# Moving scatters, shared items, weight buffers and sums between an expert layer and the attention chain behind it

**Profile.** How to read it: one execution, slowest core, us unless ns; L and a number is a source line. 1 busy time by engine, 2 the same in 40 slices (tenths; PEclk the granted TensorE clock), 3 DMA queues, 4 the chain that set the end, 5 groups by cost and what they waited for, 6 DMA issues and landing times. The chain is left out here.

```text
span 1036.0 us, 14639 instructions
## 1 busy us (share of the span) xinstructions
PE 901.0 (87%) x4735; PEld 701.0 (68%) x4735; DVE 569.4 (55%) x1078; ACT 334.7 (32%) x604; POOL 417.2 (40%) x328
## 2 busy tenths in 40 slices
PE   1999999698699999999949978798379798999996
PEld 1889988696466666666838966777268655656654
DVE  5578788457544434442468978577777541222221
ACT  2244343322033333343324535444144321112211
POOL 2478676003158888784322221450260006032232
PEclk9999999796799999998969989899579788999999
DMA  7411210008734534654621010100000294222210
GB/s 254 168 44 50 81 43 1 1 1 324 291 70 85 87 72 76 152 85 93 202 73 55 1 36 1 37 1 1 11 1 1 68 428 163 57 41 42 40 29 11
DMA packets 38433, 84.81 MB, mean 82 GB/s; under 512 B 9709, under 2 KB 27501, under 8 KB 35726
## 3 DMA queue, kind: packets, MB, share of 16 engines
q1 hardware_dynamic: 22190, 64.63, 17.9%
q0 software_dynamic: 16176, 19.31, 11.2%
HBM read 71.23 MB, written 20.68 MB: 89 GB/s over the span
## 5 line engine op out<-in xcount | busy, mean ns | idle before, releaser
L2455 PE MATMUL ffn_GU<-ffn_W,ffn_XTB 128*128 x252 | 91.3, 485 | 3.4 <-DVE ffn_XTB L2363 2.7
L1939 PE MATMUL ffn_GU<-ffn_W,ffn_XTB 128*128 x184 | 85.0, 605 | 0.0
L1760 POOL DMA_INDIRECT out_x<-ffn_YB,ffn_XB x23 | 35.8, 1557 | 119.7 <-DVE ffn_YB L1888 117.7
L2165 POOL DMA_INDIRECT kept_MARKED<-scratch_rows,kept_IDX x63 | 62.3, 989 | 52.4 <-DMA scratch_rows<-ffn_WEIGHT 32.9
L2347 DVE TENSOR_TENSOR ffn_GB<-ffn_GU,ffn_BIAS 128x352 f32<-128x352 f32 x63 | 33.1, 525 | 89.2 <-PE ffn_GU L2455 72.6
L2455 PEld LDWEIGHTS ffn_GU<-ffn_W,ffn_XTB 128*128 128x128 f32 x252 | 43.7, 191 | 36.3 <-issue 22.2
L1966 PE MATMUL ffn_DN<-ffn_W,ffn_HT 128*128 (+1 forms) x248 | 60.7, 389 | 5.7 <-issue 4.9
L2486 PE MATMUL ffn_DN<-ffn_W,ffn_HT 96*128 x252 | 64.9, 380 | 0.0
L2203 ACT ACTIVATE ffn_HG<-ffn_GB 128x176 f32<-128x176 f32 x63 | 22.0, 350 | 116.9 <-DVE ffn_GB L2347 93.9
L383 POOL TENSOR_TENSOR attn_RP<-attn_RP,attn_RS 128x512 f32<-128x512 f32 x32 | 40.7, 1292 | 44.5 <-DVE attn_RS L501 44.5
L1877 DVE COPY ffn_XTB<-ffn_XP 128x256 f32<-128x256 f32 x23 | 9.8, 425 | 86.8 <-PE ffn_XP L1948 86.8
(11 more groups left out here) (497 smaller groups left out, 2476.4 us busy)
## 6 DMA issues: line engine op xcount, KB each, us to landing
ffn_W<-in_f_w SPq DMA_DIRECT2D x9, 1536.0 KB, 6.6
ffn_W<-in_f_w SPq DMA_DIRECT2D x16, 608.0 KB, 17.5
attn_W<-in_L_pairs SPq DMA_DIRECT2D x8, 1088.0 KB, 4.9
scratch_rows<-in_rows_empty SPq DMA_DIRECT2D x1, 2967.0 KB, 14.3
ffn_XB<-scratch_rows SPq DMA_DIRECT2D x23, 129.0 KB, 2.1
ffn_BIAS<-in_f_bias SPq DMA_DIRECT2D x1, 2816.0 KB, 16.7
kept_STAGE<-in_f_w SPq DMA_DIRECT2D x1, 2048.0 KB, 8.8
kept_STAGE<-in_L_pairs SPq DMA_DIRECT2D x2, 768.0 KB, 5.6
```

The costliest lines, as they stand in the source:

```text
L1760: pool.indirect_dma_start(out[:, :], bass.IndirectOffsetOnAxis(ap=XB[:, i % NB, D:D + 1].bitcast(I32), axis=0), YB[:, i % 3, :], None, bou ...
L1939: last = pe.matmul(GU[:, m, :], x, weights(e, k * 2 * HID3 + m * HID3, HID3), start=k == 0, stop=k == KD - 1)
L2165: pool.indirect_dma_start(XB[:, i % NB, :], None, DR["rows0"][:, :], bass.IndirectOffsetOnAxis(ap=IDX[:, i:i + 1], axis=0)).then_inc(rows_ ...
L2455: last = pe.matmul(GU[:, n % 2, 0:2 * HID], XTB[:, i % 2, k * P:(k + 1) * P], flat[:, bass.ds(e * WIDTH0 + k * 2 * HID, 2 * HID)], start=k ...
```

**Starting point.**

- median of 3 runs: 1038.11 us (1037.35 to 1041.6)
- the profiled execution's own time: 1037.82 us
- its span: 1036.0 us
- mean granted TensorE clock: 0.922
- PE busy: 901.0 us, 87%
- DVE, POOL, ACT busy: 569.4, 417.2, 334.7 us
- end of the expert layer (first matmul of the chain): 485.11 us
- last scatter in the chain starts; GpSimd adds the sums from: 511.17; 519.53 us
- first score matmul of the next attention: 540.63 us

**Computes.**

```python
x = x + tanh(g_xattn[0]) * L0_xattn(layernorm(x), ctx)
x = x + tanh(g_ffn[0]) * L0_ffn(layernorm(x))          # the expert layer
x = x + tanh(g_xattn[1]) * L1_xattn(layernorm(x), ctx) # its weights are folded in the "chain"
...
def L0_ffn(x):      # E = 16 experts, hidden 176, top 6, one shared expert of hidden 352
    probs = softmax(x @ gate_w.T); _, idx = top_k(probs + gate_b, 6)
    cw = einsum('tk,tke->te', take_along_axis(probs, idx, 1), one_hot(idx, E))
    for e in range(E):
        y += cw[:, e] * ((silu(x @ w1[e].T + b1[e]) * (x @ w3[e].T + b3[e])) @ w2[e].T + b2[e])
    z = silu(x @ ws1.T + bs1) * (x @ ws3.T + bs3) @ ws2.T + bs2
    return y + z
def L1_xattn(x, ctx):   # 16 heads
    q_r = einsum('bshq,hqr->bhsr', einsum('bshk,hkq->bshq', x @ Wq.T, w_kc_q), W_qr)
    k_r = einsum('bld,hdr->bhlr', rope(ctx), W_kr)
    attn = softmax(einsum('bhsr,bhlr->bhsl', q_r, k_r))
    return einsum('bhsl,bld->bhsd', attn, rope(ctx)) @ w_kc_kv @ Wo.T
```

**Patch.** The shared items after the first three are placed evenly, so that the last one follows the last tile. GpSimd issues 60 scatters in the expert layer, one in each step of its loop, and three are left over (before: 55, none in every eighth step, eight left over). The routing's scratch lies in a buffer NEXT that takes the chain's first weights once the routing is done; WB is gone, and the chain's other weight buffer is STAGE. In the chain the sync queue asks for the last round's weights after the sums. GpSimd adds the two sums to each other and to X; VectorE measures tiles 0 to 3 in the third round and 4 to 7 in the fourth, where it also normalises the first half of X. The transposes go to the PSUM banks of PB instead of GB. `measure` is a BATCH_NORM_STATS2 and a BATCH_NORM_AGGREGATE of one tile on VectorE.

```diff
@@ norm
-            return dict(..., ready=xt_ready, xn_ready=xn_ready, ...)
+            return dict(..., ready=xt_ready, std_ready=std_ready, xn_ready=xn_ready, ...)
@@ latent_chain
-                WB = sbuf(ctx, "WB", [P, 2, F_END])
-                nrm = norm(ctx, "a1", [GB[:, j, :] for j in range(4)])
+                nrm = norm(ctx, "a1", [PB[:, j, :] for j in range(4)], 1)
@@ latent_chain, sync
-                        for g in range(ROUNDS):
-                            for c, rows, cols in SECTIONS if g > 0 else ():
+                        def weights(g):
+                            for c, rows, cols in SECTIONS:
                                 if g >= 2:
                                     sp.wait_ge((kr_ps, bt_ps, y_ps)[c], g - 1)
                                 sp.dma_start(W2[g % 2][0:rows, :, cols], A["L1_pairs"][...]).then_inc(w_in[c][g % 2], 16)
+
+                        weights(1)
+                        weights(2)
                         for i in range(2):
                             sp.wait_ge(sums_done[i], 16 * ((TILES0 + 1 - i) // 2))
                         ...
                                 sp.dma_start(dst[:, tiles, :], DR[src]...).then_inc(taken[half], 16)
+                        weights(3)
@@ latent_chain, gpsimd
                             pool.tensor_tensor(XN[:, t, :], SUM[:, t, :], XN[:, t, :], ALU.add).then_inc(whole, 1)
+                            pool.wait_ge(whole, t + 1)
+                            pool.tensor_tensor(X[:, t, :], X[:, t, :], XN[:, t, :], ALU.add).then_inc(added, 1)
@@ latent_chain, scalar
+                            if g == ROUNDS - 1:
+                                early_root(act, measured, rooted)
@@ latent_chain, vector
+                        def gauge(t):
+                            dve.wait_ge(added, t + 1)
+                            measure(dve, stats, t).then_inc(measured, 1)
+
+                        def normalise(h):
+                            tiles = slice(T // 2 * h, T // 2 * (h + 1))
+                            dve.wait_ge(nrm["std_ready"] if h else rooted, 1)
+                            dve.reciprocal(RSTD[:, tiles], STD[:, tiles]).then_inc(inverted, 1)
+                            dve.wait_ge(inverted, h + 1)
+                            for t in range(T // 2 * h, T // 2 * (h + 1)):
+                                dve.tensor_scalar(XN[:, t, :], X[:, t, :], MOM[:, t, 0:1], RSTD[:, t:t + 1],
+                                                  ALU.subtract, ALU.mult).then_inc(nrm["xn_ready"], 1)
 ...
                             dve.tensor_copy(AF[...], PB[:, 0, 0:4 * R]...).then_inc(a_sb, 1)
+                            if last:
+                                gauge(4)
 ...
                             dve.tensor_copy(BT[...], PB[:, 2, :]).then_inc(bt_sb, 1)
+                            if last:
+                                gauge(5)
                             dve.wait_ge(y_hi, g + 1)
                             dve.tensor_tensor(y_part(g, 1), PB[:, 3, :], ...).then_inc(y_lo, 1)
+                            if last:
+                                gauge(6)
+                                gauge(7)
                             for h in range(4):
                                 dve.wait_ge(g_hi, 4 * g + h + 1)
                                 dve.tensor_tensor(g_part(g, h, 1), g_bank(h), ...).then_inc(g_lo, 1)
-                        for t in range(T):
-                            dve.wait_ge(whole, t + 1)
-                            dve.tensor_tensor(X[:, t, :], X[:, t, :], XN[:, t, :], ALU.add).then_inc(added, 1)
-                            dve.wait_ge(added, t + 1)
-                            measure(dve, stats, t).then_inc(measured, 1)
-                        nrm["vector"](dve)
+                                if g == ROUNDS - 2 and h >= 2:
+                                    gauge(2 * h - 4)
+                                    gauge(2 * h - 3)
+                                if last and h == 1:
+                                    normalise(0)
+                        normalise(1)
                         nrm["vector_low"](dve)
@@ latent_chain, tensor
-                        pe.wait_ge(g_lo, 4 * ROUNDS)
+                        pe.wait_ge(y_lo, ROUNDS)
                         nrm["tensor"](pe)
@@ routed_many
-            IN_STAGE = 55
-            EARLY, EVERY = 3, 8
+            IN_STAGE = 60
+            EARLY = 3
+            LATE = T - EARLY
 ...
-                if (i + 1) % EVERY == 0 and EARLY + i // EVERY < T:
-                    ORDER.append(("shared", EARLY + i // EVERY))
+                if (i + 1) * LATE // NT > i * LATE // NT:
+                    ORDER.append(("shared", EARLY + i * LATE // NT))
 ...
-                PR = sbuf(ctx, "PR", [P, 4, T, E])
+                PLACESB = NEXT[:, 0:1024].bitcast(BF16).rearrange("p (a e) -> p a e", e=E)
+                PR = NEXT[:, 2944:3456].rearrange("p (a t e) -> p a t e", a=4, t=T)
 ...
@@ routed_many, sync
-                        sp.wait_ge(shared_added, T)
+                        sp.wait_ge(idx_ready, 1)
+                        sp.wait_ge(y_ready, 8)
                         for rows, cols in (...):
-                            sp.dma_start(STAGE..., A["L1_pairs"][0:2, ...]).then_inc(stage_in, 16)
+                            sp.dma_start(NEXT..., A["L1_pairs"][0:2, ...]).then_inc(stage_in, 16)
@@ routed_many, gpsimd
                         for i in range(NT):
                             if i + AHEAD < NT:
                                 gather(i + AHEAD)
-                            if i % 8 < 7 and added < IN_STAGE:
+                            if added < IN_STAGE:
                                 pool.wait_ge(y_ready, added + 1)
                                 scatter(pool, added)
                                 added += 1
@@ routed_many, tensor
                         turn_h(ITEMS - 1)
-                        down(ITEMS - 2, owner[NT - 2])
-                        down(ITEMS - 1, owner[NT - 1])
+                        down(ITEMS - 2, owner[NT - 1])
+                        down(ITEMS - 1, None)
```

More of the change, by code:

```diff
@@ L284, in tensor @@
                     last.then_inc(xt_turned, 1)
-            return dict(vector=vector, vector_low=vector_low, deviation=deviation, scalar=scalar, tensor=tensor, ready=xt_ready, xn_ready=xn_ready, xn_count=T - T // 2 * normalised)
+            return dict(vector=vector, vector_low=vector_low, deviation=deviation, scalar=scalar, tensor=tensor, ready=xt_ready, std_ready=std_ready, xn_ready=xn_ready, xn_count=T - T // 2 * normalised)
         def latent_rope(Y, AT):
@@ L720, in _, with latent_chain @@
                                     early_norm(dve, rooted)
-        def latent_chain(GS, Y, W, SUM, stage_in, scatter, scattered):
+        def latent_chain(GS, Y, W, WB, SUM, stage_in, scatter, scattered):
             with ExitStack() as ctx:
-                WB = sbuf(ctx, "WB", [P, 2, F_END])
                 AF = sbuf(ctx, "AF", [P, 2, 2, 192])
@@ L745, in latent_chain @@
                 taken = [sem(ctx, f"taken_{i}") for i in range(2)]
-                whole, added, measured, stats = (sem(ctx, s) for s in ("sums_whole", "sums_added", "measured", "stats"))
+                whole, added, measured, stats, rooted, inverted = (sem(ctx, s) for s in ("sums_whole", "sums_added", "measured", "stats", "first_roots", "inverted"))
                 def y_part(g, i):
@@ L799, in _ @@
                     def _(dve):
+                        def gauge(t):
[9 more added lines that the diff above has]
+                                                  ALU.subtract, ALU.mult).then_inc(nrm["xn_ready"], 1)
                         dve.wait_ge(padded, 1)
                         for g in range(ROUNDS):
+                            last = g == ROUNDS - 1
                             dve.wait_ge(a_ps, g + 1)
@@ L1985, in _, with routed_many @@
                         down(ITEMS - 1, before)
-        def routed_many(gate, STAGE, MARKED, YB, IDX, stage_in):
+        def routed_many(gate, STAGE, NEXT, MARKED, YB, IDX, stage_in):
             E, NT, NB, NY, HID, ROW = E0, TILES0, 12, 23, HID0, ROW0
-            IN_STAGE = 55
-            EARLY, EVERY = 3, 8
+            IN_STAGE = 60
+            EARLY = 3
+            LATE = T - EARLY
             ORDER = [("shared", t) for t in range(EARLY)]
@@ L2042, in routed_many @@
                 ZEROB = sbuf(ctx, "ZEROB", [P, P], BF16)
-                PR = sbuf(ctx, "PR", [P, 4, T, E])
+                PLACESB = NEXT[:, 0:1024].bitcast(BF16).rearrange("p (a e) -> p a e", e=E)
+                OHB = NEXT[:, 1024:2048].bitcast(BF16).rearrange("p (t e h j) -> p t e h j", t=T, e=E, h=2)
+                OHJ = NEXT[:, 2048:2560].bitcast(BF16).rearrange("p (t e j) -> p t e j", t=T, e=E)
+                PRE = NEXT[:, 2560:2944].rearrange("p (a t e) -> p a t e", a=2, t=T)
+                PR = NEXT[:, 2944:3456].rearrange("p (a t e) -> p a t e", a=4, t=T)
```

(24 more changed lines are left out.)

**Estimate beforehand.** Bounds: TensorE without gaps in the expert layer, GpSimd nearly full; behind the chain TensorE waits 12.23 us for VectorE's adds, measurements and normalisation. Sum -7.2 - 1 + 1.5: 1038.1 becomes 1031 us, between 1026 and 1036.

**After the run.** About level: a run takes 0.23% more time than it did.

The changed kernel takes 1038.8 us (median of 42 runs, 1032.65 to 1045.23), the kernel before 1037.24 us (42 runs, 1032.11 to 1041.6). The ratio is 1.0023, with a 95% interval of 1.0012 to 1.0034: slower by 0.2%, where about 0.7% faster had been forecast (1031 against 1038.1 us). The profiled execution has a span of 1038.0 us against 1036.0 before.

The account below looks back on a forecast made before the run.

Parts of the forecast that it names:

- the price of the expert layer: Expert layer: the six skipped scatters before the last gather cost GpSimd 11.3 us; entered in the sum as +1.5 us.
- strongest way to no gain: Layer and chain: GpSimd starves TensorE from mid-layer and the last weights queue late, 8 us together, time 1039 us.
- the last weights queue behind the sums: Chain: part of the bad case, 8 us together with GpSimd, at 3.16 us per tile, starving TensorE.
- one normalisation stays behind VectorE's last remainder: Behind the chain: only 0.17 + 1.38 us stay; second half normalised about 529.5 instead of 536.7, a 7.2 us gain.
- the two measurements and the first half's normalisation: Chain's last round: some 2.7 us more VectorE work pushes its last remainder from 525.2 to about 527.9.
- The last gather: Expert layer: moves from 461.2 to about 472.5 us, while TensorE wants its rows about 473.5.
- a stall of 2 us: End of expert layer: gathered rows need 2 to 3 us to land, so TensorE stalls for about 2 us.
- end of the layer 1 to 2 us later: Expert layer: after TensorE's stall for the last gathered rows, the layer ends 1 to 2 us later.
- The sums are ready in time: Chain: three scatters instead of eight have to end there, so the sums are in time.
- the 12 the prediction had: Chain: with three scatters instead of eight to end there, the sums are read some 12 us earlier.
- the gaps of the last two rounds: Chain: VectorE's measuring goes into its gaps there; two measurements find no gap, part of some 2.7 us more work.
- The 1 us hoped for from the clock: Behind the chain: perhaps 1 us more gain, since TensorE idles less at the lower clock.

**Why the prediction was wrong.**

**The outcome.** The changed kernel is 0.23% slower than the one before (1038.8 against 1037.24 us, ratio 1.0023, interval 1.0012 to 1.0034). The main cause is the price of the expert layer, which the prediction put at 1.5 us: five scatters moved from the chain into it. With the chain of the kernel before and the changed layer, 60 scatters in the layer give a ratio of 1.0063 (1.0042 to 1.0085) and 55, with no scatter in every eighth step and eight left over, 1.0001 (0.9982 to 1.0021): 0.62%, 6.4 us. The second loss is in the chain, where the last weights now queue behind the sums: in the profiled execution a wait of 4.17 us and 3.23 us more for the products after it at the lower clock. From the changed layer with the old chain (1.0063) to the whole change (1.0023) the time falls by 0.40%, 4.1 us, two ratios timed apart, each good to about 0.2%; so of the 7.6 us that are won behind the chain the typical execution keeps about 4, and the layer's 6.4 outweigh them.

The two losses do not simply add. With the new chain, going back to 55 scatters in the layer and eight left over did not win the 6.4 us but lost 6.8 more (1045.79 us, ratio 1.0089, 1.0062 to 1.0117): the layer took 5.1 us less, and TensorE then stood 10.03 us in the chain for the last weights, which wait behind all the scatters. In the traces the first score comes 1.7 us later than in the changed kernel; 4.1 us more lie behind it, in unchanged code, and stay unexplained. So the scatters cost where they are put: in the layer they hold the layer's end, and in the chain they hold the new order of the sync queue.

The prediction had described this outcome itself, as its strongest way to no gain: GpSimd starves TensorE in the layer and the last weights queue behind the sums, 8 us together, 1039 us. In the two traces the layer and the chain lose 3.54 + 4.23 = 7.8 us. It was taken for the unlikely case. That its number fits so well is partly luck: the first round of the chain ran at full clock in one trace and not in the other, and without those 3.25 us the loss would be 11 us.

**Right: what is won behind the chain.** It was predicted that one normalisation stays behind VectorE's last remainder, and that this is worth 7.2 us and perhaps 1 more. From the end of the chain's last product to the first score TensorE needed 17.55 us before and 9.92 after, 7.63 us less; its waits for normalised X there fell from 12.23 to 4.3 us. VectorE's last remainder ends 4.7 us after the chain's last product instead of 2.2: the 2.5 us more are the two measurements and the first half's normalisation, which the sum had at 2.7.

**Right: how late the gathers become.** The last gather was put 11.3 us later, at 472.5 us; it starts at 474.06, of which 1.87 us are an offset from before the layer's gathers.

**Wrong: what late gathers cost.** The prediction compared the last gather alone with the moment at which TensorE would want it, found it just in time, and priced a stall of 2 us and an end of the layer 1 to 2 us later. But a gather's slot was 3.19 us on GpSimd, TensorE's tile 2.69 us, and shared items give GpSimd time only every twelve or thirteen tiles. TensorE waited for rows seven times, once at 400 us and from 432 us on six times, 4.4 us in all, and the layer took 3.5 us more than before in this trace, although the rest of the layer's change (shared items spread, first weights early) goes with 1.6 us less (with 55 scatters 203.50 us against 205.13). In the five traces with 60 scatters where no step leaves one out, the chain starts 208.65 to 210.03 us after the first gather, in the three with 55 and spread shared items 203.50 to 203.58: 5.1 to 6.5 us. The term stood in the sum at 1.5 us and measures 5 to 6.5: mis-sized by a factor of three to four.

**Missed: GpSimd ends the layer.** The sum took TensorE's end for the layer's end. In all seven traces of kernels that issue 60 scatters in the layer, the next stage starts 4.24 us after the end of GpSimd's last scatter, although TensorE stands idle for anything from 1.5 to 9.4 us before it. In the changed kernel TensorE starts the next stage at 490.52 us, 1.10 us after the other engines' last work (VectorE's, 489.42); where GpSimd is done early that step takes 0.3 us, so 0.8 us of the stage's length are GpSimd's end and the rest are late rows. The plainest sight of it is the kernel in which gathers had priority (60 scatters, none in every eighth step): TensorE never waited for rows, was done at 484.05 us, and stood 9.34 us until the next stage began. It took 1043.1 us. So in neither of the two orders tried has GpSimd room for these scatters in the layer: early ones delay gathers, late ones delay the end.

**Missed as the likely case: sums and weights in one queue.** "The sums are ready in time" and "the last weights queue behind the sums" stood in the prediction, the second as part of the unlikely bad case. The sync queue works in order, and its wait for the scatters stands ahead of the last weights. TensorE waits 4.17 us for them. With eight scatters left over it waits 10.03: they reach it at 521.28 instead of 520.74 us, although it is ready 5.3 us sooner. With none left over the wait was 1.36 us in the one trace taken. Asking for the weights first does not help: the sums came at 517.38 instead of 512.81 us, VectorE, which measures them between the chain's copies, held TensorE for 3.13 us, and the kernel took 1040.48 us, ratio 1.0049. The chain now depends on the sums through VectorE's order as well, which it did not before. Also the sums came only 6.7 us earlier, not the 12 the prediction had: the chain starts 5.4 us later, and scatters beside weight loads land slowly, the last left-over one had to wait until 7.6 us after the one two before it was issued.

**Missed: the measurements do not all fit into VectorE's gaps.** The prediction put them into the gaps of the last two rounds and charged the chain nothing for them. Four of them, and the third round's last remainder, stand ahead of the copy that TensorE's fourth round reads. In the kernel with 55 scatters in the layer and none left over, where sums and weights are early, TensorE stood 1.74 us at that place and the round took 12.20 us, with a stretch at a granted clock of 0.54 to 0.60, against 8.74 us with the old chain: 3.5 us. In the changed kernel's trace this is hidden behind the wait for the weights.

**The clock.** The 1 us hoped for from the clock did not come; behind the stall in the fourth round the products ran at 0.50 (1.2 GHz) for a while, 3.23 us more than in the third round. The first round ran at full clock in this trace, at the lower one in the trace before, 3.25 us apart. Of the five traces with the changed layer two show one and three the other, so it is not counted for the change; without it the change's first score would stand 5.3 us behind that of before (1.87 of them from ahead of the layer's gathers), not 2.0.

**What stays open.** With the three left-over scatters simply dropped, 6 to 7 us were expected back in the chain; the median was 1040.84 us, ratio 1.0049 (1.0026 to 1.0072), no better than the change, while its one profiled execution took 1032.85. Why the typical execution is so much slower was not found; the unchanged code behind the first score alone differs by 5.6 us between traces, so that a part of the 8 us may lie there and not in the chain. With 55 scatters, none left over, the median was 1032.07, ratio 0.9971. Of those 8.8 us the layer's share in the traces is 6.0 us (209.55 against 203.58 us from first gather to chain). Not tried were: the last weights from a queue of their own, half of the sums, the last weights and then the other half in one queue, and VectorE's copy for the fourth round ahead of its measurements.

**What to carry to other kernels.**

Before moving work onto an engine that is off the path, add up its time per step over the stage and compare it with the pace of the engine that leads: here 3.19 us of GpSimd against a tile of 2.69 us and one shared item in twelve or thirteen tiles, with the 1.88 us per scatter that the skipped steps had left free as the only slack. A look at the last step alone prices a growing lag too low, and the end of the stage belongs to whichever engine is last, its closing time included. And when a wait moves into an in-order queue or an in-order engine, everything behind it inherits the wait: list what stands behind it. Letting the weights go first only moved the wait here; another queue for them would be the next thing to try.

**What the runs showed of the hardware.**

- GpSimd needed 4.24 us from the end of its last scatter's bar to the start of the next stage, the same to 0.01 us in all seven traces in which it was the last engine; in the four in which its last scatter ended earlier (4.8 to 5.9 us before that start), the next stage began 0.3 us after the last work of the others. The Trainium skill ("Perfetto Trace Analysis", section "DMA Instruction — SWDGE (GPSIMD)") says that such an instruction's recorded end is the end of descriptor generation, not of the data's movement. The traces agree that the bar ends early: a scatter's bar is 1.55 us, and in the chain the next one into the same tensor was let go 7.6 us after it began. Whether the 4.24 us are that landing or something else of GpSimd's no run here shows; that they do not vary, where the times to let the next scatter go do, speaks against the landing.
- A scatter issued while 2 MB loads of weights ran held back the next one into its tensor until 7.6 us after its start (changed kernel, 492.18 to 499.80 us), and at most 3.7 us when they were done (the change with 55 scatters in the layer and eight left over, 500.71 to 504.43 us, where the second was not held back). Fewer scatters in the loaded stretch save less than their count says.
- The unchanged code from the first score to the end of the span took 493.89 to 499.45 us in the eleven traces.
- Single executions of one kernel spread over 1.2% (42 runs of the changed one from 1032.65 to 1045.23 us), and a profile can be of the fastest of eleven. Differences of 0.3% were read from medians here, and traces only for where the time lies.
